# Layer 0 attention of a small audio tower: scores and values on four 64 by 64 tiles

## The chip, the cores and the metric

The kernel runs on one core of a Trainium2 chip. The metric is the device time of one execution in microseconds, here the median of three runs. One further execution was recorded by the hardware profiler, and every row below is from it. In rows, PE is the TensorE matmul stream, PEld its weight loads, DVE is VectorE, ACT ScalarE, POOL GpSimd and SP SyncE.

## The reference, cut to what matters

The input is 64 sequences of 15 tokens (960 tokens) with 256 features. Layer 0's attention has 16 key and value heads of 64 features, and two query heads for each of them. A token sees itself and the earlier tokens of its own sequence; a bias grows with the distance and has its own slope for each query head.

```python
q, k, v = split(layernorm(h) @ W_qkv)        # 32 query heads, 16 key/value heads, 64 features each
s = (q @ k.T) * 64**-0.5 + slope[head] * (key_pos - query_pos)   # other sequences, later keys: masked
h = h + (softmax(s) @ v) @ W_out
```

Before it stands a token projection, after it a mixture of eight experts, a second attention with heads of 16, and a quantised feed-forward; none of these is changed.

## The kernel before, in words

All arithmetic of the attention is fp32, and each fp32 matmul appears as two records in the trace (a transposition as one). Four sequences make a group of 60 tokens (`GRP`), so that there are 16 groups, in two halves `c` of 8 groups (480 tokens, `TC`). The eight passes of a loop over `i` each handle two key heads (`r` = 0, 1) with their two query heads (`hq` = 0, 1). Each engine's work is written out by hand as a queue of its own (`pair`), and semaphores join the queues.

PE's order in a pass is: project k and q of half 0 (`project_qk`, L447); turn the probabilities of the half before (`turn_probs`, L479); scores of half 0 (`scores`, L457); output projection of the last pass's half 0 (`project_out`, L504); product with values of its half 1 (`weigh_values`, L490); project the values (`values`, L467); then the same for half 1, without `values`. So a product comes between an output projection and a projection. The first pass has no output projections, and after the loop the last half's probabilities, products and projections follow alone.

Scores take, for a group, the queries of both heads as weights: 128 partitions are the 64 features of two key heads, 120 columns the 60 queries of two query heads. The moving operand `kB` holds the keys of both heads block-diagonally, with zeros elsewhere, so that one matmul gives 120 by 120 scores: rows are query head and query, columns key head and key. Each half of 8 groups fills two PSUM banks (four groups each); each bank has its own increment of `s_done`. VectorE adds the mask from PSUM into `sc` (L1080), one addition for a bank, takes the maximum (L1085), subtracts it (L1087); ScalarE exponentiates (L853); VectorE sums and inverts (L1092, L1094); GpSimd multiplies (L1504). PE turns each group's 120 by 128 probabilities, and ScalarE copies them to `pT` (L849). The product takes `vB` as weights, also block-diagonal (two heads' keys by two heads' features), with 120 moving columns. ScalarE copies each of its two banks to `oT` (L874), for the output projection; VectorE adds that to `h` (L1114). ScalarE copies keys and queries out of PSUM (L835, L840), and ScalarE and VectorE the values (L863, L1104). GpSimd zeroes `kB`, `vB` and the pads of `sc` once ahead of the loop. SP's queue loads the next pass's weights when this pass's projections are done (L367), and the expert weights of the next stage behind them.

Other places that the rows show: layer 1's attention has scores on tiles of 32 rows by 64 columns (L728) and products on tiles of 128 rows by 32 columns (L755); the experts' first matmuls run as pairs on tiles of 128 by 64 (L595, L598), with six transpositions of 128 columns between them (L613); L265 has 120 columns of weights and one moving column; L273 are filler matmuls.

Of the kernel before, what the change touches and what calls it, by code (L numbers as in the profile page):

```python
# [9 lines left out]
ALU = mybir.AluOpType  # L10
ACT = mybir.ActivationFunctionType
AX = mybir.AxisListType
# [38 lines left out]
def build(nc, a, out):  # L51

    ctx = ExitStack()
    with ctx:
# [24 lines left out]
        QT_AT, KT_AT, PT_AT, V_AT, OT_AT, S_AT = 0, 1920, 2880, 3840, 5888, 7808  # L79
# [17 lines left out]
        w_out = cut(WOUT_AT, 512).rearrange("p (h n) -> p h n", h=2)  # L97
# [104 lines left out]
        keys_zeroed = sem("keys_zeroed")  # L202
# [9 lines left out]
        wo_done = sem("wo_done")  # L212
        route_in, route_const_in, rows_stored = sem("route_in"), sem("route_const_in"), sem("rows_stored")
# [127 lines left out]
        def _(sp):  # L341
# [7 lines left out]
            sp.dma_start(mask0[0:120], a["mask0"]).then_inc(mask0_in, 16)  # L349
# [61 lines left out]
        def _(pe):  # L411
# [60 lines left out]
            def turn_probs(n, c, first=False):  # L472
                pe.wait_ge(prob_set, n + 1)
                for b in range(2):
# [1200 lines left out]
```

## Time and profile before

| | |
|---|---|
| median of three runs | 658.05 us (657.71 to 661.8) |
| profiled execution | 662.74 us, of which the span is 659.8 |
| TensorE busy in the span | 586.7 us (89%) |
| VectorE, ScalarE, GpSimd busy | 331.4, 243.8, 98.9 us |
| mean granted TensorE clock | 0.935 of 2.4 GHz |

The busy share counts time in which an engine has at least one instruction under way; matmuls overlap in the array, so that a record lasts longer than the distance from its start to the next one's start. Distances between starts tell what a group of matmuls costs.

### The profile page before, as it was taken

The numbers are of one execution on the slowest core, as the hardware profiler recorded it, in microseconds if no ns is written. First come the engines' busy times: TensorE is split into PE (matmuls) and PEld (weight loads), VectorE is DVE, ScalarE is ACT, GpSimd is POOL, SyncE is SP. The second block draws the span as 40 slices with busy tenths as digits, with TensorE's granted clock in tenths as the row PEclk, the third lists the DMA queues.
The fourth block names the chain that finished last, engine by engine and source line by source line (L and its number), as shares of the span: only waits on it lengthen the run. The fifth ranks groups of instructions, "written<-read, shape, count | busy, mean of one in ns | idle before, by whom it ended". The sixth has DMA issues, their size and how long they took to land.

```text
span 659.8 us, 10435 instructions
## 1 busy us (share of the span) xinstructions
PE 586.7 (89%) x3854; PEld 385.4 (58%) x3855; DVE 331.4 (50%) x524; ACT 243.8 (37%) x383; POOL 98.9 (15%) x78
## 2 busy tenths in 40 slices
PE   9999999999999998978999999999989984689405
PEld 5766666667667565778455455554547754566202
DVE  1345443444644444345344334444216689865796
ACT  0344444444444443230234333344321263464424
POOL 0111011111112111001022221122130004503000
PEclk9999999999999998987999999999988996599667
DMA  9112224041313310020210100001008000000001
GB/s 311 57 48 121 72 112 169 14 183 32 151 40 143 137 45 16 14 61 16 81 33 32 32 26 21 32 32 32 25 21 250 1 1 1 1 2 1 0 0 60
DMA packets 11407, 40.02 MB, mean 61 GB/s; under 512 B 2041, under 2 KB 5809, under 8 KB 10105
## 3 DMA queue, kind: packets, MB, share of 16 engines
q1 hardware_dynamic: 9561, 34.73, 15.0%
q0 software_dynamic: 1824, 4.98, 2.4%
q8 instruction: 16, 0.26, 0.2%
q14 instruction: 6, 0.05, 0.0%
HBM read 35.25 MB, written 4.46 MB: 60 GB/s over the span
## 4 chain that ended last, share of the span: by engine, by line
PE 42%; issue 39%; DVE 9%; POOL 4%; DMA 3%; ACT 2%; POOLq 0%; SPq 0%; DVEq 0%; ACTq 0%
PE ps L595 12%; PE ps L628 8%; PE ps L273 3%; POOL arena L1504 3%; PE ps L613 2%; PE ps L422 2%; PE ps L698 2%; DVE experts L1328 1%; PE ps L257 1%; DMA arena<-ys 1%; PE ps L504 1%; PE ps L746 1%; PE ps L265 1%; DMA arena<-hs,row_in 1%; PE ps L588 1%
## 5 line engine op out<-in xcount | busy, mean ns | idle before, releaser
L595 PE MATMUL ps<-experts,arena 128*64 x304 | 97.0, 462 | 1.2 <-ACT arena L915 1.2
L598 PE MATMUL ps<-arena 128*64 128x352 f32 x304 | 97.0, 462 | 0.0
L447 PE MATMUL ps<-hn,arena 128*128 128x480 f32 x192 | 83.3, 576 | 1.7 <-ACT arena L835 0.7
L1080 DVE TENSOR_TENSOR arena<-ps,arena 120x480 f32<-120x480 f32 x32 | 21.0, 657 | 91.1 <-PE ps L457 90.5
L595 PEld LDWEIGHTS ps<-experts,arena 128*64 128x64 f32 x304 | 40.0, 137 | 42.0 <-issue 24.4
L628 PE MATMUL ps<-experts,arena 128*64 x228 | 54.8, 392 | 5.4 <-issue 2.5
L1504 POOL TENSOR_TENSOR arena<-arena,stat 120x960 f32<-120x960 f32 x16 | 28.8, 1798 | 196.8 <-DVE stat L1094 196.8
L447 PEld LDWEIGHTS ps<-hn,arena 128*128 128x128 f32 x192 | 34.1, 190 | 40.2 <-issue 25.8
L504 PE MATMUL ps<-arena 128*128 128x480 f32 x128 | 56.1, 583 | 1.0 <-ACT arena L874 0.7
L630 PE MATMUL ps<-hn,arena 128*64 128x256 f32 x228 | 54.9, 392 | 0.0
L273 PE MATMUL ps<-mean_w 128*128 128x128 f32 x318 | 49.8, 322 | 1.1 <-DVE eps L1049 1.1
L273 PEld LDWEIGHTS ps<-mean_w 128*128 128x128 f32 x318 | 47.2, 234 | 3.6 <-issue 2.8
L927 ACT ACTIVATE arena<-ps 128x352 f32<-128x352 f32 x38 | 17.6, 464 | 81.3 <-PE ps L598 81.3
L628 PEld LDWEIGHTS ps<-experts,arena 128*64 128x64 f32 x228 | 30.5, 140 | 23.6 <-issue 11.2
L1250 DVE COPY arena<-experts 128x1408 f32 x38 | 33.7, 888 | 15.2 <-issue 9.2
L598 PEld LDWEIGHTS ps<-arena 128*64 128x64 f32 x304 | 40.0, 137 | 0.0
L853 ACT ACTIVATE arena<-arena 120x960 f32<-120x960 f32 x16 | 16.1, 1004 | 63.7 <-DVE arena L1087 63.6
L1520 POOL DMA_INDIRECT ys<-arena,row_out x19 | 18.8, 987 | 138.0 <-DVE arena L1243 138.0
L504 PEld LDWEIGHTS ps<-arena 128*128 128x128 f32 x128 | 23.7, 195 | 22.9 <-issue 22.0
L490 PEld LDWEIGHTS ps<-arena 128*128 128x128 f32 x256 | 31.0, 192 | 6.4 <-issue 6.4
L1243 DVE TENSOR_SCALAR arena<-ps,slot_gate 128x256 f32<-128x256 f32 x19 | 9.2, 483 | 46.0 <-PE ps L630 46.0
L457 PE MATMUL ps<-arena 128*120 128x120 f32 x256 | 30.9, 273 | 0.7 <-ACT arena L840 0.7
(210 smaller groups left out, 994.0 us busy)
## 6 DMA issues: line engine op xcount, KB each, us to landing
experts<-experts_dram SPq DMA_DIRECT2D x8, 2176.0 KB, 8.6
arena<-w_qkv_dram SPq DMA_DIRECT2D x8, 512.0 KB, 3.6
arena<-w_out_dram SPq DMA_DIRECT2D x8, 256.0 KB, 2.6
arena<-ys SPq DMA_DIRECT2D x4, 480.0 KB, 6.8
experts<-w_up_dram SPq DMA_DIRECT2D x1, 1024.0 KB, 10.6
experts<-w_down_dram SPq DMA_DIRECT2D x1, 1024.0 KB, 12.4
arena<-x_patches_dram SPq DMA_DIRECT2D x2, 480.0 KB, 4.9
arena<-x_patches_dram SPq DMA_DIRECT2D x1, 960.0 KB, 7.4
```

The costliest lines, as they stand in the source:

```text
L273: pe.matmul(bank(b, P), mean_w[:, :], mean_w[:, :], start=True, stop=True)
L447: mm = pe.matmul(bank(banks[n]), w_qkv[:, k, col:col + P], hn[:, k, c * GC:(c + 1) * GC, 0:GRP], start=(k == 0), stop=(k == DK - 1))
L457: mm = pe.matmul(ps[0:2 * GRP, 2 + b, g * 120:(g + 1) * 120], qT[:, c * GC + 4 * b + g, :, :].rearrange("p h q -> p (h q)"), kB[:, 4 * b + ...
L490: mm = pe.matmul(ps[:, 6 + b, g * 120:(g + 1) * 120], vB[:, c * GC + 4 * b + g, :], pT[:, 4 * b + g, :], start=True, stop=True)
L504: mm = pe.matmul(bank(m if last else 4 + m), w_out[:, k, m * P:(m + 1) * P], oT[:, k, c * TC:(c + 1) * TC], start=(k == 0), stop=(k == 1))
L595: pe.matmul(ps[0:HALF, j, 0:FH], x_T[:, b, k, 0:HALF], experts[:, e, k * 2 * F + j * FH:k * 2 * F + (j + 1) * FH], start=(k == 0), stop=(k ...
L598: mm = pe.matmul(ps[HALF:P, j, 0:FH], x_T[:, b, k, HALF:P], up_b[:, k, j * FH:(j + 1) * FH], start=(k == 0), stop=(k == DK - 1))
L628: pe.matmul(ps[0:HALF, 6, 0:D], hid_T[:, b, f, 0:HALF], experts[:, e, W2_AT + f * D:W2_AT + (f + 1) * D], start=(f == 0), stop=(f == 5))
L630: mm = pe.matmul(ps[HALF:P, 6, 0:D], hid_T[:, b, f, HALF:P], down_b[:, f * D:(f + 1) * D], start=(f == 0), stop=(f == 5))
L1080: dve.tensor_tensor(sc[0:120, c, 4 * b:4 * b + 4, :, 0:GRP], ps[0:120, 2 + b, 0:TC].rearrange("p (g r k) -> p g r k", g=4, r=2), mask0[0:1 ...
L1250: dve.tensor_copy(up_b[:, :, part * F:(part + 1) * F], experts[:, e, 0:DK * 2 * F].rearrange("p (k n) -> p k n", k=DK) [:, :, part * F:(pa ...
L1504: pool.tensor_tensor(part, part, stat0[0:120, c, 2, :].unsqueeze(2).broadcast_to([120, 2 * GC, GRP]), ALU.mult).then_inc(prob_set, 1)
```

## The change

Scores and the product with the values run on four tiles of 64 rows by 64 columns: the row half is the key head, the column half the query head. `kT` holds the keys without zeros, `vB` the values without zeros, and `qT` pads each query head from 60 to 64 columns (the pads are zeroed once). The two key heads write different PSUM banks, so a bank now holds one key head for all eight groups, and both banks are ready at the end. Scores have 128 rows, 60 and 4 of padding for each query head, and the softmax runs over 128 partitions. The output projection's weights are put in the matching order. Two semaphores, `scores_begun` and `pv_begun`, are incremented by PE ahead of tiled matmuls; nothing waits for them.

```diff
-        qT = cut(QT_AT, 1920).rearrange("p (g h q) -> p g h q", g=NG, h=2)
-        kB = cut(KT_AT, 960).rearrange("p (g r k) -> p g r k", g=GC, r=2)
+        qT = cut(QT_AT, 2048).rearrange("p (g h q) -> p g h q", g=NG, h=2)
+        kT = cut(KT_AT, 480)
...
-        vB = cut(V_AT, 2048).rearrange("p (g d) -> p g d", g=NG)
-        oT = cut(OT_AT, 1920).rearrange("p (h t) -> p h t", h=2)
+        vB = cut(V_AT, 1024).rearrange("p (g d) -> p g d", g=NG)
+        oT = cut(OT_AT, 1920).rearrange("p (r t) -> p r t", r=2)
...
             def scores(i, c, first):
                 pe.wait_ge(qk_copied, 6 * i + 3 * c + 3)
-                for b in range(2):
-                    if not (first and c == 0):
-                        pe.wait_ge(s_masked, 4 * i + 2 * c - 1 + b)
-                    for g in range(4):
-                        mm = pe.matmul(ps[0:2 * GRP, 2 + b, g * 120:(g + 1) * 120],
-                                       qT[:, c * GC + 4 * b + g, :, :].rearrange("p h q -> p (h q)"),
-                                       kB[:, 4 * b + g, :, :].rearrange("p r k -> p (r k)"), start=True, stop=True)
-                    mm.then_inc(s_done, 1)
+                if first and c == 0:
+                    pe.wait_ge(q_zeroed, 1)
+                else:
+                    pe.wait_ge(s_masked, 4 * i + 2 * c)
+                pe.sem_inc(scores_begun, 1)
+                for g in range(GC):
+                    for r in range(2):
+                        for hq in range(2):
+                            mm = pe.matmul(ps[GP * hq:GP * (hq + 1), 2 + r, g * GRP:(g + 1) * GRP],
+                                           qT[HD0 * r:HD0 * (r + 1), c * GC + g, hq, :],
+                                           kT[HD0 * r:HD0 * (r + 1), g * GRP:(g + 1) * GRP], start=True, stop=True)
+                        if g == GC - 1:
+                            mm.then_inc(s_done, 1)
...
-                        mm = pe.transpose(ps[:, 4 + b, g * 120:(g + 1) * 120],
-                                          sc[0:120, c, 4 * b + g, :, :], ident[0:120, 0:120])
+                        mm = pe.transpose(ps[:, 4 + b, g * P:(g + 1) * P], sc[:, c, 4 * b + g, :, :], ident[:, :])
                     mm.then_inc(t_done, 1)
 
             def weigh_values(i, n, c, first=False):
                 pe.wait_ge(v_copied[c], i + 1)
-                for b in range(2):
-                    pe.wait_ge(pt_copied, 2 * n + b + 1)
-                    if not first:
-                        pe.wait_ge(ot_copied, 2 * n - 1 + b)
-                    for g in range(4):
-                        mm = pe.matmul(ps[:, 6 + b, g * 120:(g + 1) * 120], vB[:, c * GC + 4 * b + g, :],
-                                       pT[:, 4 * b + g, :], start=True, stop=True)
-                    mm.then_inc(pv_done, 1)
+                if not first:
+                    pe.wait_ge(ot_copied, 2 * n)
+                for g in range(GC):
+                    if g % 4 == 0:
+                        pe.wait_ge(pt_copied, 2 * n + g // 4 + 1)
+                        pe.sem_inc(pv_begun, 1)
+                    for r in range(2):
+                        for hq in range(2):
+                            mm = pe.matmul(ps[64 * hq:64 * hq + 64, 6 + r, g * GRP:(g + 1) * GRP],
+                                           vB[64 * r:64 * r + 64, c * GC + g, :],
+                                           pT[64 * r:64 * r + 64, g, hq * GRP:(hq + 1) * GRP], start=True, stop=True)
+                        if g == GC - 1:
+                            mm.then_inc(pv_done, 1)
...
-                        for r in range(2):
-                            ins = act.activation(kB[HD0 * r:HD0 * (r + 1), :, r, :],
-                                                 ps[HD0 * r:HD0 * (r + 1), banks[n], 0:TC]
-                                                 .rearrange("p (g k) -> p g k", g=GC), ACT.Copy)
-                        ins.then_inc(qk_copied, 1)
+                        act.activation(kT, bank(banks[n]), ACT.Copy).then_inc(qk_copied, 1)
...
-                    act.activation(pT[:, 4 * b:4 * b + 4, :], bank(4 + b), ACT.Copy).then_inc(pt_copied, 1)
+                    act.activation(pT[:, 4 * b:4 * b + 4, :].rearrange("p g (h q) -> p g h q", h=2),
+                                   ps[:, 4 + b, :].rearrange("p (g h q) -> p g h q", g=4, h=2)[:, :, :, 0:GRP],
+                                   ACT.Copy).then_inc(pt_copied, 1)
...
             def copy_out(n, c):
-                for b in range(2):
-
-                    act.wait_ge(pv_done, 2 * n + b + 1)
-                    t0 = c * TC + b * 4 * GRP
-                    act.activation(oT[:, :, t0:t0 + 4 * GRP].rearrange("p h (g q) -> p g h q", g=4),
-                                   bank(6 + b).rearrange("p (g h q) -> p g h q", g=4, h=2),
-                                   ACT.Copy).then_inc(ot_copied, 1)
+                for r in range(2):
+                    act.wait_ge(pv_done, 2 * n + r + 1)
+                    act.activation(oT[:, r, c * TC:(c + 1) * TC], bank(6 + r), ACT.Copy).then_inc(ot_copied, 1)
...
-                for b in range(2):
-                    dve.wait_ge(s_done, 2 * n + b + 1)
+                for r in range(2):
+                    dve.wait_ge(s_done, 2 * n + r + 1)
                     dve.tensor_tensor(
-                        sc[0:120, c, 4 * b:4 * b + 4, :, 0:GRP],
-                        ps[0:120, 2 + b, 0:TC].rearrange("p (g r k) -> p g r k", g=4, r=2),
-                        mask0[0:120, i, :, :].unsqueeze(1).broadcast_to([120, 4, 2, GRP]), ALU.add).then_inc(s_masked, 1)
+                        sc[:, c, :, r, 0:GRP], bank(2 + r).rearrange("p (g k) -> p g k", g=GC),
+                        mask0[:, i, r, :].unsqueeze(1).broadcast_to([P, GC, GRP]), ALU.add).then_inc(s_masked, 1)
...
-            pool.memset(kB, 0.0).then_inc(keys_zeroed, 1)
+            pool.memset(qT[:, :, :, GRP:GP], 0.0).then_inc(q_zeroed, 1)
             pool.wait_ge(hn_set, 2)
-            pool.memset(vB, 0.0).then_inc(blocks_zeroed, 1)
             pool.memset(sc[:, :, :, :, GRP:GP], 0.0).then_inc(blocks_zeroed, 1)
```

The other softmax operations read and write `sc` and `stat0` on 128 partitions where they had 120, and the copies of the values write `vB` without the block offset.

## Rows read from the trace of the kernel before

**Rows 1.** The page's first part: busy time, share of the span, instructions.

```profile
PE 586.7 (89%) x3854; PEld 385.4 (58%) x3855; DVE 331.4 (50%) x524; ACT 243.8 (37%) x383; POOL 98.9 (15%) x78
```

**Rows 2.** Windows: length, busy PE, PEld, DVE, ACT, POOL, granted clock, DMA.

```profile
154.00:183.00 29.00, 28.89 (x153) 19.50 (x152) 13.90 (x20) 12.01 (x22) 3.40 (x3) 1.00 0.28 104
```

**Rows 3.** PE's timeline, half a pass: start, us to the last end, group.

```profile
160.74 0.99 PE L479 MATMUL ps<-ident,arena 120*128 120x120 f32 x8
161.64 1.93 PE L457 MATMUL ps<-arena 128*120 128x120 f32 x16
163.41 3.39 PE L504 MATMUL ps<-arena 128*128 128x480 f32 x8
166.64 1.94 PE L490 MATMUL ps<-arena 128*128 128x120 f32 x16
168.41 5.00 PE L447 MATMUL ps<-hn,arena 128*128 128x480 f32 x12
173.25 0.99 PE L479 MATMUL ps<-ident,arena 120*128 120x120 f32 x8
```

**Rows 4.** SP's timeline: the load of the next pass's q, k, v weights.

```profile
161.08 0.33 SPq L367 DMA_DIRECT2D arena<-w_qkv_dram  x1
...
190.26 0.33 SPq L367 DMA_DIRECT2D arena<-w_qkv_dram  x1
```

**Rows 5.** Waits from 66 to 241 us: total, times, longest.

```profile
PEld ps L447 <- DVE arena L1104: 5.3, 6, 0.9
```

**Rows 6.** Timeline of all engines: the softmax chain's second mask addition and its end.

```profile
163.61 0.66 DVE L1080 TENSOR_TENSOR arena<-ps,arena 120x480 f32<-120x480 f32 x1 [0.18 <-PE ps L457]
...
169.23 1.80 POOL L1504 TENSOR_TENSOR arena<-arena,stat 120x960 f32<-120x960 f32 x1 [14.86 <-DVE stat L1094]
```

**Rows 7.** PE's timeline in layer 1's attention: tiled scores, tiled product, what follows.

```profile
539.71 1.16 PE L728 MATMUL ps<-experts 32*64 32x120 f32 x64 [1.57 <-DVE experts L1360]
540.80 2.94 PE L273 MATMUL ps<-mean_w 128*128 128x128 f32 x24
...
586.36 1.05 PE L755 MATMUL ps<-experts 128*32 128x60 f32 x64 [0.73 <-issue]
587.33 1.09 PE L746 MATMUL ps<-ident,arena 128*128 128x128 f32 x8
```

**Rows 8.** PE's timeline: matmuls of one moving column, and what follows.

```profile
602.20 1.84 PE L265 MATMUL ps<-mean_w,arena 128*120 128x1 f32 x16
603.90 1.14 PE L273 MATMUL ps<-mean_w 128*128 128x128 f32 x8
```

**Rows 9.** PE's timeline in the expert stage: tiled, whole, tiled again.

```profile
411.68 0.46 PE L595 MATMUL ps<-experts,arena 128*64 x1
...
411.98 0.46 PE L595 MATMUL ps<-experts,arena 128*64 x1
...
412.38 0.87 PE L613 MATMUL ps<-ident,arena 128*128 128x128 f32 x6
413.18 0.51 PE L595 MATMUL ps<-experts,arena 128*64 x1
...
413.53 0.46 PE L595 MATMUL ps<-experts,arena 128*64 x1
```

**Rows 10.** One line's instructions: semaphore waits in PE's sequencer, ns min/median/max.

```profile
L640 PEldq EVENT_SEMAPHORE  x16: 51/51/51, 327.1 to 463.0; - x16
```

**Rows 11.** The page's DMA issues: KB each, us from issue to landing.

```profile
arena<-w_qkv_dram SPq DMA_DIRECT2D x8, 512.0 KB, 3.6
```

**Rows 12.** PE's timeline in the first passes: the projection that waits.

```profile
54.81 1.88 PE L447 MATMUL ps<-hn,arena 128*128 128x480 f32 x4 [0.72 <-ACT arena L835]
```

**Rows 13.** Timeline of all engines after the loop.

```profile
258.62 1.04 PE L479 MATMUL ps<-ident,arena 120*128 120x120 f32 x8 [2.51 <-POOL arena L1504]
...
266.97 0.57 ACT L874 ACTIVATE arena<-ps 128x480 f32<-128x480 f32 x1 [0.32 <-PE ps L490]
267.59 3.49 PE L504 MATMUL ps<-arena 128*128 128x480 f32 x8 [0.66 <-ACT arena L874]
```

More of the change, by code:

```diff
@@ L212, in build @@
         wo_done = sem("wo_done")
+        pv_begun, scores_begun = sem("pv_begun"), sem("scores_begun")
         route_in, route_const_in, rows_stored = sem("route_in"), sem("route_const_in"), sem("rows_stored")
@@ L829, in copy_qk @@
                     if n == 0:
-                        if first and c == 0:
-                            act.wait_ge(keys_zeroed, 1)
-                        else:
+                        if not (first and c == 0):
                             act.wait_ge(s_done, 4 * i + 2 * c)
-                        for r in range(2):
-                            ins = act.activation(kB[HD0 * r:HD0 * (r + 1), :, r, :],
-                                                 ps[HD0 * r:HD0 * (r + 1), banks[n], 0:TC]
-                                                 .rearrange("p (g k) -> p g k", g=GC), ACT.Copy)
-                        ins.then_inc(qk_copied, 1)
+                        act.activation(kT, bank(banks[n]), ACT.Copy).then_inc(qk_copied, 1)
                     else:
-                        act.activation(qT[:, c * GC:(c + 1) * GC, n - 1, :],
+                        act.activation(qT[:, c * GC:(c + 1) * GC, n - 1, 0:GRP],
                                        bank(banks[n]).rearrange("p (g q) -> p g q", g=GC), ACT.Copy,
@@ L848, in copy_probs @@
                         act.wait_ge(pv_done, 2 * n)
-                    act.activation(pT[:, 4 * b:4 * b + 4, :], bank(4 + b), ACT.Copy).then_inc(pt_copied, 1)
+                    act.activation(pT[:, 4 * b:4 * b + 4, :].rearrange("p g (h q) -> p g h q", h=2),
+                                   ps[:, 4 + b, :].rearrange("p (g h q) -> p g h q", g=4, h=2)[:, :, :, 0:GRP],
+                                   ACT.Copy).then_inc(pt_copied, 1)
             def exps(i, c):
                 act.wait_ge(s_less, 2 * i + c + 1)
-                act.activation(sc[0:120, c, :, :, 0:GRP], sc[0:120, c, :, :, 0:GRP], ACT.Exp).then_inc(exp_done, 1)
+                act.activation(sc[:, c, :, :, 0:GRP], sc[:, c, :, :, 0:GRP], ACT.Exp).then_inc(exp_done, 1)
             def copy_values(i, first):
                 act.wait_ge(v_done, 2 * i + 1)
-                if first:
-                    act.wait_ge(blocks_zeroed, 1)
-                else:
+                if not first:
                     act.wait_ge(pv_done, 4 * i - 2)
@@ L863, in copy_values @@
                         ins = act.activation(
-                            vB[64 * r:64 * r + 64, half:8:2, 64 * r:64 * r + 64],
+                            vB[64 * r:64 * r + 64, half:8:2, :],
                             ps[64 * half:64 * half + 64, 1, 0:512].rearrange("p (t r d) -> p t r d", t=4, r=2)[:, :, r, :],
@@ L1091, in sums @@
                 dve.wait_ge(exp_done, n + 1)
-                dve.tensor_reduce(stat0[0:120, c, 1, :], rows(c), AX.X, ALU.add).then_inc(sum_done, 1)
+                dve.tensor_reduce(stat0[:, c, 1, :], rows(c), AX.X, ALU.add).then_inc(sum_done, 1)
                 dve.wait_ge(sum_done, n + 1)
-                dve.reciprocal(stat0[0:120, c, 2, :], stat0[0:120, c, 1, :]).then_inc(rec_done, 1)
+                dve.reciprocal(stat0[:, c, 2, :], stat0[:, c, 1, :]).then_inc(rec_done, 1)
             def copy_values(i, first):
                 dve.wait_ge(v_done, 2 * i + 2)
-                if first:
-                    dve.wait_ge(blocks_zeroed, 1)
-                else:
+                if not first:
                     dve.wait_ge(pv_done, 4 * i)
@@ L1104, in copy_values @@
                         ins = dve.tensor_copy(
-                            vB[64 * r:64 * r + 64, 8 + half:16:2, 64 * r:64 * r + 64],
+                            vB[64 * r:64 * r + 64, 8 + half:16:2, :],
                             ps[64 * half:64 * half + 64, 0, 0:512].rearrange("p (t r d) -> p t r d", t=4, r=2)[:, :, r, :])
@@ L1592, in layer0_mask @@
     rel = (t[None, :] - t[:, None]).astype(np.float32)
-    m = np.empty((2, GRP, 16, GRP), np.float32)
+    m = np.zeros((2, GP, 16, GRP), np.float32)
     for hq in range(2):
         for kv in range(16):
-            m[hq, :, kv, :] = np.where(seen, slopes[2 * kv + hq] * rel, np.float32(-1e30))
-    return m.reshape(120, 8, 2, GRP)
+            m[hq, 0:GRP, kv, :] = np.where(seen, slopes[2 * kv + hq] * rel, np.float32(-1e30))
+    return m.reshape(P, 8, 2, GRP)
 def layer1_masks():
```

22 lines of the change are left out of this document (11 added, 11 removed).

## The prediction

> **What bounds the kernel now.** I read the page's busy shares first [rows 1], then one stage, because shares are averages over stages. The change touches only layer 0's attention, some 240 us. In a window of 29 us inside it TensorE (PE) is busy for 28.89 us, VectorE for half and ScalarE for less, at a granted clock of 1.00, the 2.4 GHz level [rows 2]. Each pass of the loop over eight head pairs repeats this. The order of PE's work over a pass comes from its timeline [rows 3]: projections of q and k, turning the probabilities, scores, output projection, product with the values, and (in one half of the pass) the values. Each group starts as the one before ends. The reader should see two equal blocks there: scores from 161.64 to 163.41 and the product from 166.64 to 168.41, 1.77 us each, sixteen records for eight matmuls (fp32 gives two records each). A pass has two of each, 7.1 of its 29.2 us (161.08 to 190.26 on SP's queue [rows 4]). The one regular stall is in the projection that waits for VectorE's copies of the values, at most 0.9 us a pass [rows 5]; the change leaves it. So in the steady passes PE sets the end, and what PE saves counts, until the softmax chain or a weight load comes too late.
>
> The softmax chain runs beside PE. After scores end at 163.41 the second mask addition starts at 163.61, and GpSimd's multiplication ends at 169.23 + 1.80 = 171.03; PE wants the result at 173.25 [rows 3, 6]. That is 2.2 us in hand. The other half has more, since the values lie in it.
>
> **The blocks, step by step.** Now a block has 8 groups, each one 128-row matmul with 120 moving columns, half of whose products are with zeros. After it has 8 groups of four matmuls on four 64 by 64 tiles, each 60 columns: 64 records for 16, in 16 rounds of four. If the four run together, a round streams 60 columns where a record streamed 120.
>
> No row of before has a 64 by 64 tile, so I bound a round. The nearest by size is layer 1's product with values: 64 records of 60 columns on four tiles of 128 by 32 take 587.33 - 586.36 = 0.97 us, 61 ns a round of four [rows 7]. The nearest by load is layer 1's scores: 64 records on 32 by 64 tiles take 540.80 - 539.71 = 1.09 us [rows 7], with 120 columns in eight tiles; if what counts is records, that is 68 ns for four. Loading weights is the other candidate: matmuls of one column on 120-column weights come every (603.90 - 602.20) / 16 = 106 ns [rows 8], so a 64-column load is an estimated 106 x 64/120 = 57 ns, if loads of different tiles overlap. The lower end is half of that 106, 53 ns, for a round of half the columns. I take 61, the row nearest in columns and records, with the ends 53 and 68: 0.97 us a block, 0.85 to 1.09.
>
> The array must also change from whole to tiled and back. In the expert stage, tiled matmuls normally follow each other by 0.30 us (411.68, 411.98). From the last one to the first transposition is 0.40; the six transpositions take 413.18 - 412.38 = 0.80 where eight of the attention's take 0.90, so six would take 0.675; the first tiled step afterwards takes 0.35 [rows 3, 9]. Excess 0.10 + 0.13 + 0.05 = 0.28 us for out and in together.
>
> The product: 0.97 + 0.28 = 1.25 in place of 1.77, saving 0.52. The scores: the same, plus the new semaphore increment, which stands behind the wait for the copied q where nothing is queued ahead. Its price isn't shown; a semaphore wait alone on PE's queue takes 0.051 us [rows 10], and I take 0.05. Below zero I exclude, since it adds an instruction and removes none; above, it could drain the array, worth one switch, 0.14 to 0.28. So 1.30, saving 0.47. In the product the two increments stand behind waits that are long met, and if they are handled ahead of the array, as the 0.051 us waits in the expert stage seem to be, the 3.2 us output projection before them hides them: nothing. Without that cover they cost what a drain does.
>
> The transpositions grow from 120 to 128 columns: 0.90 x 8/120 = 0.06 us per half. One half thus saves 0.47 + 0.52 - 0.06 = 0.93 us, **0.93 x 2 in a steady pass**.
>
> **What lies beside.** Key copies become one activation for two; the block-diagonal zeroes go; pads are zeroed once before the loop. All of this is off PE's path, and I cost it at nothing. The mask additions, maxima, exponentials and multiplication keep their elements per partition, with 128 partitions for 120, so the same time. But both score banks are now ready only at the block's end, so the first mask addition, 0.66 us, no longer hides under the second half. The block ends about 0.47 earlier against 0.66 more behind it: counted from its start the chain stays within 0.2 us of what it was. PE's way to the turning shrinks by 0.47 + 0.52, so the 2.2 us in hand become about 1.1. Likewise both copies of the product's output now follow the block; PE doesn't need them for a projection of 3.2 us or more, except in the last pass. On SP's queue, the q, k and v weights are issued at 161.08, land 3.6 us later, and are wanted at 168.41 [rows 3, 4, 11]: 3.7 us in hand, 2.7 after. The expert weights behind them move earlier by as much and are wanted only in the next stage.
>
> **Where the sum holds.** The first pass lacks the cover: its second turning is late because the projection at 54.81 waits for the key copy, ScalarE's copies being behind the exponential [rows 12]. There I count no gain; the shorter key copy may pay for the later mask. In the tail PE waits for GpSimd until 258.62, and the last projection at 267.59 for the last copy [rows 13]; the scores' gain is used up by the chain, and the product's (0.52) by its copy (0.57). So 13 of 16 halves gain: seven with the product of the pass before, six of the second kind. **13 x 0.93 = 12.1 us.** The profiled execution took 662.74 us (span 659.8 and 2.9 around it), 4.7 above the median of the runs; from it I would get 650.6, and from the median 658.05 the same difference gives **646.0**.
>
> **Rivals.** *The two column tiles of a row group don't overlap* (or the four run as pairs, so that the change doesn't do what it says). Place: each round of a block. Then two loads, or two streams, follow each other: 2 x 57 = 114 ns a round, 1.82 us a block, 2.10 with the switch against 1.77 for the product and 2.15 for the scores, +0.77 with the transpositions; 13 halves give 10.0, and the four exposed blocks of head and tail some 1.5: **669.6, slower**. The saving of 0.93 over 32 rounds is 29 ns, so it decides from 90 ns a round. For it: with 64 columns the load is as long as the stream, so nothing hides it twice. Against it: layer 1's product has four column tiles on one row group at 61 ns, and layer 1's scores two loads of 64 columns per row group in every round of eight at 136 ns, where 120 columns alone take 106 to 111 [rows 3, 7, 8]. The Trainium skill, TensorE: Matmul & The Clock Gate, "Part 3: Packing small matmuls", says that a weight load overlaps with matmuls in flight only where the row group differs, which would make this rival true here, with the 669.6 above. By that rule layer 1's four column tiles could not share a round; the trace disagrees, for narrower loads. I leave it 0.13.
>
> *The increments act as barriers.* Each empties the array, at 0.14 to 0.28 us; three a half less the 0.05 counted are 0.37 to 0.79, times 13 is 4.8 to 10.3: **651 to 656**, say 653.5. For it: nothing in the trace shows an increment alone on PE's queue. Against it: semaphore waits there cost nothing visible [rows 10]. 0.18.
>
> *The softmax chain takes PE's place.* From 1.1 us more on the chain the turning waits; if strided masks and copies took 2.1 more, eight passes would lose 8: **654**. Against it: the same element counts per partition. 0.05.
>
> **How the numbers follow.** The forecast has 0.62; 0.02 are left for other mishaps. Its own range: blocks at 0.85 give 26 x 0.12 = 3.1 less, 642.9; at 1.09, 649.1; head and tail each 0.5 either way. The range 642 to 660 takes in the barriers, and leaves out the slower rival and a little below, under 0.2. A change of 1%, 6.6 us, is about what separates a change from none here, with runs before from 657.71 to 661.8. Faster by over 1% (below 651.5): nearly all of the forecast, a third of the barriers, a part of the chain: 0.67. Slower by as much: the overlap rival and a little, 0.14. Same: 0.19.
>
> **What would show it.** In the timeline the blocks of scores and product should be 64 records in about 1.25 us from first start to the next group's first start; a pass should take 27.3 us for 29.2; the turning should find its data ready; PE should still be busy throughout at clock 1.00. Blocks of 2.1 us mean the first rival, a gap in the middle of the product, at its second increment, the second, and idle PE before the turning, released by GpSimd, the third. The prediction is wrong on size if a switch costs other than 0.28, and in kind if the granted clock falls inside the passes.

## The result and the profile after

The changed kernel takes 648.93 us, the median of 4 runs (648.01 to 649.87), against 657.88 for the kernel before (4 runs, 657.49 to 661.8). The ratio is 0.9843, with a 95% interval of 0.9807 to 0.9878. The prediction was 646.0, in a range of 642 to 660. The profiled execution took 648.74 us, with a span of 646.9.

The page's busy share of TensorE (PE) hardly moves, and the window over one pass in the middle of the loop shows why: PE is still busy there for 27.15 of 27.40 us (28.89 of 29.00 before), at the same clock of 1.00 [rows 1, 2]. The time went out of the work, not out of waits. The page's first part, busy time and share:

```profile
PE 568.4 (88%) x5390; PEld 360.5 (56%) x5391; DVE 329.9 (51%) x524; ACT 231.9 (36%) x367; POOL 96.4 (15%) x77
```

One pass in the view of windows, with the columns of [rows 2]:

```profile
150.70:178.10 27.40, 27.15 (x346) 16.85 (x345) 13.70 (x20) 10.63 (x20) 3.60 (x2) 1.00 0.30 110
```

PE's timeline of the changed kernel over most of a pass answers to [rows 3]. The columns are start, us to the group's last end, engine, line, operation, tile, shapes and count. L485 turns the probabilities, L462 is the scores, L514 the output projection, L498 the product with the values, L448 the projections of q and k, L473 the values. Ends are modelled, so I read distances from start to start.

```profile
154.95 1.04 PE L485 MATMUL ps<-ident,arena 128*128 128x128 f32 x8
155.96 1.16 PE L462 MATMUL ps<-arena 64*64 64x60 f32 x64
157.04 3.49 PE L514 MATMUL ps<-arena 128*128 128x480 f32 x8
160.46 1.16 PE L498 MATMUL ps<-arena 64*64 64x60 f32 x64
161.76 5.09 PE L448 MATMUL ps<-hn,arena 128*128 128x480 f32 x12
166.69 1.04 PE L485 MATMUL ps<-ident,arena 128*128 128x128 f32 x8
167.70 1.16 PE L462 MATMUL ps<-arena 64*64 64x60 f32 x64
168.79 3.49 PE L514 MATMUL ps<-arena 128*128 128x480 f32 x8
172.21 1.16 PE L498 MATMUL ps<-arena 64*64 64x60 f32 x64
173.29 3.84 PE L473 MATMUL ps<-arena,hn 128*128 128x128 f32 x32
```

The scores go from 1.77 to 157.04 - 155.96 = 1.08 us. The product takes 173.29 - 172.21 = 1.08 in one half and 161.76 - 160.46 = 1.30 in the other, where the loop ends. The neighbours grow a little: the output projection 3.42 for 3.23, the turning 1.01 for 0.90, q and k 4.93 for 4.84. In this pass the view shows no wait ahead of any group; in three others it shows 0.17 to 0.20 us without a releaser ahead of the projection of q and k, at the loop's end, which run h below is about.

The softmax chain's last step (GpSimd, L1500) ends at 163.33 + 1.80 = 165.13, and PE wants it at 166.69: 1.56 us in hand. The weights for q, k and v, issued at 155.29 with 3.6 us to landing as before [rows 11], are wanted at 161.76: 2.9 us in hand. The rows are from the timelines of GpSimd and of SP's queue:

```profile
163.33 1.80 POOL L1500 TENSOR_TENSOR arena<-arena,stat 128x960 f32<-128x960 f32 x1 [13.76 <-DVE stat L1093]
...
155.29 0.33 SPq L368 DMA_DIRECT2D arena<-w_qkv_dram  x1
```

In the head there are two new waits, 0.54 us for the first reload of the weights and 0.29 for GpSimd, and the wait for the key copy [rows 12] is longer. In the tail PE still waits for GpSimd and for the last copy [rows 13]. PE's timeline at both ends:

```profile
36.20 1.16 PE L462 MATMUL ps<-arena 64*64 64x60 f32 x64 [0.75 <-ACT arena L844]
...
49.96 3.48 PE L448 MATMUL ps<-hn,arena 128*128 128x480 f32 x8 [0.54 <-DMA arena<-w_qkv_dram]
54.69 1.88 PE L448 MATMUL ps<-hn,arena 128*128 128x480 f32 x4 [1.25 <-ACT arena L842]
56.86 1.09 PE L485 MATMUL ps<-ident,arena 128*128 128x128 f32 x8 [0.29 <-POOL arena L1500]
...
247.45 1.09 PE L485 MATMUL ps<-ident,arena 128*128 128x128 f32 x8 [3.56 <-POOL arena L1500]
...
256.19 3.49 PE L514 MATMUL ps<-arena 128*128 128x480 f32 x8 [1.12 <-ACT arena L876]
259.52 2.98 PE L258 MATMUL ps<-h,mean_w 128*128 128x480 f32 x7
```

The same two ends of the kernel before, its first scores and layer 1's first norm matmul:

```profile
35.28 1.94 PE L457 MATMUL ps<-arena 128*120 128x120 f32 x16 [0.66 <-ACT arena L840]
...
270.92 3.38 PE L257 MATMUL ps<-h,mean_w 128*128 128x480 f32 x8
```

I call the stretch from the first scores to layer 1's first norm matmul the attention stretch. It is 270.92 - 35.28 = 235.64 us before and 259.52 - 36.20 = 223.32 after: **12.32 us less**, where the prediction's sum was 12.1. By parts: head to the second turning 21.24 to 20.66 (-0.58), the passes to the last scores 192.65 to 181.37 (-11.28), tail 21.75 to 21.29 (-0.46). What lies outside the stretch is 424.2 us of the span before and 423.6 after; over all fourteen profiles of this case it runs from 420.8 to 426.3 without regard to the change. So the medians, 9 us apart, can carry some us of that, and the stretch is the finer measure, though each is from one execution (run j shows how far it repeats).

### The profile page after: what moved, and what is told of

It reads as the page before. It is cut to its first block, busy times and chain, and to the rows that moved or that the text cites. A ratio compares the mean times of both kernels' runs of the same rounds, so it can differ in the third digit from the quotient of the medians.

```text
span 646.9 us, 13518 instructions
## 1 busy us (share of the span) xinstructions
PE 568.4 (88%) x5390; PEld 360.5 (56%) x5391; DVE 329.9 (51%) x524; ACT 231.9 (36%) x367; POOL 96.4 (15%) x77
## 3 DMA queue, kind: packets, MB, share of 16 engines
HBM read 35.28 MB, written 4.46 MB: 61 GB/s over the span
## 4 chain that ended last, share of the span: by engine, by line
PE 43%; issue 38%; DVE 10%; POOL 4%; DMA 3%; ACT 2%; POOLq 0%; SPq 0%; DVEq 0%; ACTq 0%
PE ps L605 13%; PE ps L638 8%; PE ps L274 4%; POOL arena L1500 3%; PE ps L623 2%; PE ps L708 2%; PE ps L423 2%; DVE experts L1325 2%; PE ps L258 2%; DMA arena<-ys 1%; PE ps L514 1%; PE ps L266 1%; PE ps L756 1%; PE ps L598 1%; DMA arena<-hs,row_in 1%
## 5 line engine op out<-in xcount | busy, mean ns | idle before, releaser
L448 PE MATMUL ps<-hn,arena 128*128 128x480 f32 x192 | 83.8, 579 | 3.6 <-ACT arena L842 1.2
L1080 DVE TENSOR_TENSOR arena<-ps,arena 128x480 f32<-128x480 f32 x32 | 19.5, 652 | 88.0 <-PE ps L462 88.0
L514 PE MATMUL ps<-arena 128*128 128x480 f32 x128 | 57.4, 593 | 1.4 <-ACT arena L876 1.1
L448 PEld LDWEIGHTS ps<-hn,arena 128*128 128x128 f32 x192 | 34.4, 189 | 42.5 <-issue 32.6
L1500 POOL TENSOR_TENSOR arena<-arena,stat 128x960 f32<-128x960 f32 x16 | 28.8, 1798 | 186.5 <-DVE stat L1093 186.5
L859 ACT ACTIVATE arena<-arena 128x960 f32<-128x960 f32 x16 | 16.1, 1004 | 63.1 <-DVE arena L1086 63.1
L514 PEld LDWEIGHTS ps<-arena 128*128 128x128 f32 x128 | 23.7, 195 | 24.1 <-issue 21.9
L473 PE MATMUL ps<-arena,hn 128*128 128x128 f32 x256 | 30.7, 278 | 0.0
L844 ACT ACTIVATE arena<-ps 128x480 f32<-128x480 f32 x32 | 18.3, 571 | 34.7 <-PE ps L448 34.7
```

The lines of the kernel that those rows point to most:

```text
L448: mm = pe.matmul(bank(banks[n]), w_qkv[:, k, col:col + P], hn[:, k, c * GC:(c + 1) * GC, 0:GRP], start=(k == 0), stop=(k == DK - 1))
L473: mm = pe.matmul(ps[:, 1 - vb, t * P:(t + 1) * P], hn[:, k, 8 * vb + 2 * t:8 * vb + 2 * t + 2, :], w_qkv[:, k, 3 * P:4 * P], start=(k == 0 ...
L514: mm = pe.matmul(bank(m if last else 4 + m), w_out[:, k, m * P:(m + 1) * P], oT[:, k, c * TC:(c + 1) * TC], start=(k == 0), stop=(k == 1))
L1080: dve.tensor_tensor(sc[:, c, :, r, 0:GRP], bank(2 + r).rearrange("p (g k) -> p g k", g=GC), mask0[:, i, r, :].unsqueeze(1).broadcast_to([P ...
L1500: pool.tensor_tensor(part, part, stat0[:, c, 2, :].unsqueeze(2).broadcast_to([P, 2 * GC, GRP]), ALU.mult).then_inc(prob_set, 1)
```

## The experiments

**Theory:** PE bounds the passes, and each block's gain is the shorter block less the change of the array from whole to tiled and back. **Rivals:** column tiles of a row group exclude each other; the increments act as barriers; order and instruction supply matter as much as the tiles. All times are medians; the steady pass is the distance from one start of the values to the next, in the middle of the loop.

Each ratio is against runs of the kernel before on the same chip as that run; a kernel with a single run has none. The span, the stretch and the pass are those of the one profiled execution.

| kernel | us (runs) | ratio to before, 95% | span | attention stretch | steady pass |
|---|---|---|---|---|---|
| before | 657.88 (4) | | 659.8 | 235.64 | 29.18 |
| after | 648.93 (4) | 0.9843, 0.9807 to 0.9878 | 646.9 | 223.32 | 27.43 |
| a, scores alone | 651.25 (4) | 0.9879, 0.9805 to 0.9954 | 649.5 | 228.73 | 28.22 |
| b, product alone | 655.18 (10) | 0.9934, 0.9896 to 0.9971 | 655.5 | 230.20 | 28.38 |
| c, more increments | 667.91 (2) | 1.0111, 0.9982 to 1.024 | 666.3 | 239.96 | 29.65 |
| d, blocks adjacent | 647.19 (5) | 0.9802, 0.9743 to 0.9861 | 649.0 | 223.72 | 26.71 |
| e, one tile at a time | 682.21 (1) | | 680.3 | 256.92 | 31.83 |
| f, column pairs | 661.45 (1) | | 659.6 | 234.98 | 28.91 |
| g, row pairs | 663.26 (1) | | 661.4 | 236.19 | 28.91 |
| h, loop end moved | 648.99 (4) | 0.9823, 0.9756 to 0.989 | 647.4 | 222.56 | 27.22 |
| i, adjacent and tail | 643.38 (6) | 0.9757, 0.9717 to 0.9797 | 639.8 | 217.25 | 26.72 |
| j, before again | 662.5 (10) | 1.0019, 0.9984 to 1.0054 | 661.9 | 236.61 | 29.18 |
| k, half the columns | 648.47 (1) | | 646.7 | 222.45 | 27.37 |
| l, d again | 645.27 (4) | 0.9794, 0.9731 to 0.9857 | 643.4 | 219.81 | 26.72 |

**a and b, each half of the change alone.** In a the product keeps its form of before, in b the scores do, with all that feeds and drains them.

```
# a: product as before (b: the scores instead)
-  mm = pe.matmul(ps[64 * hq:64 * hq + 64, 6 + r, g * GRP:(g + 1) * GRP], vB[64 * r:64 * r + 64, ...], ...)
+  mm = pe.matmul(ps[:, 6 + b, g * 120:(g + 1) * 120], vB[:, c * GC + 4 * b + g, :], pT[:, 4 * b + g, :], ...)
```

> Scores on four 64 by 64 tiles and the padded softmax as in the changed kernel; the product with the values as before (block-diagonal values, 120 moving columns). Theory: the parts add, each pays its own change of the array's mode. From the trace of the changed kernel, turning plus scores take 2.09 us for 2.67, and the output projection behind them 3.42 for 3.23: 0.39 a half, so a pass takes 28.4 us (29.2 before, 27.4 with both) and the kernel about 5 us less than before, 653. Rival: the tiles pay only where the queue is well ahead of the array, as in the product; then scores alone give under 2 us, 656 or more.

> The product on four 64 by 64 tiles as in the changed kernel; scores as before (120 rows, block-diagonal keys). Theory: the product's blocks take 1.08 us (before the values) and 1.30 (before the projections) for 1.77, and the group behind them 0.1 more: a pass takes 28.2 us, the kernel about 6.3 us less than before, 651.5. With the scores alone the two gains add up to the 1.75 us a pass of the whole change within 0.15. Rival: the two parts share something (a mode change, the queue), and the sum misses by over 0.3 us a pass.

PE's timeline of a, from the turning to the product, then of b, the output projection and the product of each half:

```profile
156.59 1.04 PE L485 MATMUL ps<-ident,arena 128*128 128x128 f32 x8
157.59 1.16 PE L462 MATMUL ps<-arena 64*64 64x60 f32 x64
...
162.01 1.94 PE L495 MATMUL ps<-arena 128*128 128x120 f32 x16
```

```profile
161.62 3.39 PE L510 MATMUL ps<-arena 128*128 128x480 f32 x8
164.95 1.16 PE L494 MATMUL ps<-arena 64*64 64x60 f32 x64
...
171.17 0.99 PE L480 MATMUL ps<-ident,arena 120*128 120x120 f32 x8
...
173.85 3.39 PE L510 MATMUL ps<-arena 128*128 128x480 f32 x8
177.17 1.16 PE L494 MATMUL ps<-arena 64*64 64x60 f32 x64
...
182.03 5.47 PE L448 MATMUL ps<-hn,arena 128*128 128x480 f32 x12
```

In a, turning, scores and output projection take 162.01 - 156.59 = 5.42 us for 5.90 before (0.90 + 1.77 + 3.23): 0.48 less a half, 0.96 a pass, as the passes say (29.18 to 28.22). In b, output projection, product and projections take 171.17 - 161.62 = 9.55 for 9.84 [rows 3] in the half with the loop's end, 0.29 less, and with the values 182.03 - 173.85 = 8.18 for 184.61 - 175.93 = 8.68 before in the other, 0.50 less; the pass gets 0.80 shorter. The two passes' savings add to 1.76 where both together save 1.75, and the stretch's 6.91 and 5.44 to 12.35 where both save 12.32 (closer than the tails repeat, as j shows). The two halves of the change are independent, which is what a bound by PE asks for; with a softmax chain or a load taking over they would not add.

**h, the loop's end moved.** The product of the first half, which was the last thing in the loop's body, is put first in it; the second pass is written out ahead of the loop, so that the order of PE's work stays.

```
-                weigh_values(i, 2 * i, 0, first)     # at the end of pair(i)
...
+            with pe.Fori(2, NPAIR) as i:
+                weigh_values(i - 1, 2 * i - 2, 0)
                 pair(i)
```

> The changed kernel with the loop's end moved ahead of the second product, so that the branch follows an output projection and not a tiled block. The order of the work is the same. Theory: the product before the projections takes 1.30 us where the other takes 1.08 because the branch stands right behind 128 short instructions, with the queue no longer ahead; moved, both take 1.08 and a pass 27.2, in all 1.3 us less. Rival: the 0.2 us are the projection's own start from tiled mode (480 columns against 128); then nothing changes.

PE's timeline of h, that product and what follows:

```profile
159.13 1.16 PE L498 MATMUL ps<-arena 64*64 64x60 f32 x64
160.22 5.10 PE L448 MATMUL ps<-hn,arena 128*128 128x480 f32 x12
```

The same product now takes 160.22 - 159.13 = 1.09 for 1.30, and the pass 27.22 for 27.43. The projection still follows a tiled block, so its own start isn't the cause, and the 0.21 were the loop's end: it stands behind 64 short matmuls. The kernel before had the same end behind sixteen longer ones, where the product takes 1.77 us with it [rows 3] and 180.94 - 179.16 = 1.78 without. The passes together get 1.37 us shorter (181.37 to 180.00 from the second turning to the last scores) for 1.3 expected; the stretch gains only 0.76, its tail being 0.80 longer, and the whole time doesn't resolve it (648.99 against 648.93).

**e, f and g, which tiles overlap.** The scores' 64 records are the same; only their order changes: e finishes one tile before the next, f takes the two column tiles of a row group in turn, g the two row groups of a column tile.

```
-  for g in range(GC):  for r in range(2):  for hq in range(2):     # after
+  for r in range(2):   for hq in range(2): for g in range(GC):     # e
+  for r in range(2):   for g in range(GC): for hq in range(2):     # f
+  for hq in range(2):  for g in range(GC): for r in range(2):      # g
```

> The changed kernel with the scores' matmuls in another order: all eight groups on one tile, then on the next. The product stays. Theory: the gain is the overlap of four tiles; one tile alone is bound by its own loads of 64 columns at 58 ns a record, so 64 records take 3.7 us and each scores block 2.65 us more, some 40 us in all. Rival: the gain is that 60 columns move where 120 did and the zeros are gone; then the order doesn't matter and a block stays at 1.08.

> The changed kernel with the scores in the order that alternates only between the two column tiles of one row group (first all groups of one key head, then of the other). Theory: column tiles overlap like row tiles, loads too: 32 rounds of two at 58 ns, 1.87 us, the block 2.0 us. Rival (the skill's rule that a load overlaps only with another row group's matmuls): no overlap, 3.7 us.

> The changed kernel with the scores in the order that alternates only between the two row tiles of one column half (first all groups of one query head, then of the other). Theory: 32 rounds of two at 58 ns, the block 2.0 us, the same as for column pairs. Rival (overlap only between row groups): 2.0 us here and 3.7 for column pairs; or, if the reverse holds, 3.7 here.

The scores' start and the next group's, in e, f and g:

```profile
174.19 3.36 PE L462 MATMUL ps<-arena 64*64 64x60 f32 x64
177.49 3.49 PE L513 MATMUL ps<-arena 128*128 128x480 f32 x8
```

```profile
173.80 1.90 PE L462 MATMUL ps<-arena 64*64 64x60 f32 x64
175.64 3.49 PE L513 MATMUL ps<-arena 128*128 128x480 f32 x8
```

```profile
174.88 1.90 PE L462 MATMUL ps<-arena 64*64 64x60 f32 x64
176.72 3.49 PE L514 MATMUL ps<-arena 128*128 128x480 f32 x8
```

The blocks take 3.30, 1.84 and 1.84 us for the 1.08 of four tiles. One tile at a time gives 3.30 / 64 = 52 ns a record, so a 64 by 64 matmul is no gain by itself: e is slower than the kernel before. Two at a time give 58 ns a pair, four 68 ns a round (all from start to start, with the way out of the tiling in them). So one record takes 52 ns and each further tile in a round adds 5 to 6 ns, up to the four tried here, and column neighbours overlap as fully as row neighbours. This ends the first rival at its root. The blocks came out shorter than forecast (3.7 us for one tile, 2.0 for pairs); e's forecast rested on 58 ns for a record on its own tile. The Trainium skill, TensorE: Matmul & The Clock Gate, "Part 3: Packing small matmuls", lets a weight load overlap only with matmuls of another row group; by that rule f would have been as slow as e, and it is as fast as g. The measurement decides.

**k, half the columns.** Each matmul of the scores streams 30 key columns for 60; the scores of the other 30 keys of each group are left out.

```
-  kT[HD0 * r:HD0 * (r + 1), g * GRP:(g + 1) * GRP]
+  kT[HD0 * r:HD0 * (r + 1), g * GRP:g * GRP + GRP // 2]
```

> The scores' four matmuls of a round stream 30 key columns for 60, with the same loads and the same number of instructions; the scores of the other 30 keys of each group are left out. It asks what sets the 58 ns of a tiled round (64 records in 1.09 us with entry). If the moving columns do, the scores' block falls to about 0.6 us and the pass from 27.43 to about 26.5. If loads or the number of records do, it stays at 1.09 and the pass at 27.4.

PE's timeline of k, the scores and what follows:

```profile
166.75 1.13 PE L462 MATMUL ps<-arena 64*64 64x30 f32 x64
167.82 3.49 PE L514 MATMUL ps<-arena 128*128 128x480 f32 x8
```

The block takes 1.07 us where 60 columns take 1.08: the moving columns don't set it. On one tile the rate of records doesn't either, since four tiles run at 17 ns a record and one tile at 52; what is left there is a record's fixed time on its own tile, the load of its weights or something as constant. For the round of four, a limit on the rate of records is not excluded: layer 1's 64 records take 0.97 us on four tiles and 1.09 on eight [rows 7], 15 to 17 ns a record as here, though a round of eight, with 120 columns, then takes 136 ns. No run here varied the number of records or the width of the load, so these stay unseparated.

**c, more increments.** Each of the new semaphore increments on PE's queue is made five times.

```
                 pe.sem_inc(scores_begun, 1)
+                pe.sem_inc(scores_begun, 1)    # four more; the same for pv_begun
```

> The changed kernel with each of the semaphore increments ahead of tiled matmuls made five times instead of once. Theory: an increment costs PE's sequencer 0.05 to 0.1 us and the array nothing as long as the queue is ahead; so scores, whose increment follows a wait just met, lose 0.2 to 0.4 us a block, the product nothing at its start and little in its middle: 3 to 8 us in all. Rival: each increment empties the array, 0.14 us or more, four more at three places a half: 1.7 us a half, 25 us in all, with a gap of 0.5 us in the middle of each product.

PE's timeline of c: turning and scores, then the product in its two parts and what follows.

```profile
163.81 1.04 PE L489 MATMUL ps<-ident,arena 128*128 128x128 f32 x8
165.45 1.16 PE L466 MATMUL ps<-arena 64*64 64x60 f32 x64 [0.60 <-issue]
...
169.96 0.69 PE L506 MATMUL ps<-arena 64*64 64x60 f32 x32
171.00 0.69 PE L506 MATMUL ps<-arena 64*64 64x60 f32 x32 [0.35 <-issue]
171.72 5.09 PE L448 MATMUL ps<-hn,arena 128*128 128x480 f32 x12
```

Turning to scores goes from 1.01 to 165.45 - 163.81 = 1.64: 0.63 for four more, 0.16 each where nothing covers them. The product goes from 1.30 to 1.76, 0.46 for eight more; the gap in its middle is the four at its second wait, some 0.12 each, while the four at its start stand behind the output projection and show none. The stretch grows by 239.96 - 223.32 = 16.6 us, where the theory had 3 to 8 and the rival 25, so neither price was right. An increment that PE waits on costs two to three times the 0.05 that I took; whether the first of them also empties the array isn't told by four more behind it. The change itself pays little of this: it has at most 0.11 in all between turning and scores (1.01 for 0.90, of which the wider transpositions were put at 0.06), and nothing in the middle of the product, whose 1.08 equals the scores'.

**d, l and i, tiled blocks next to each other.** The output projection is moved behind the product, so that scores and product follow each other and the array changes its tiling half as often. i does the same in the tail.

```
                 scores(i, 0, first)
-                    project_out(i - 1, 2 * i - 2, 0)
                     weigh_values(i - 1, 2 * i - 1, 1)
+                    project_out(i - 1, 2 * i - 2, 0)
# i, after the loop:
             turn_probs(2 * NPAIR - 1, 1)
-            project_out(NPAIR - 1, 2 * NPAIR - 2, 0)
             weigh_values(NPAIR - 1, 2 * NPAIR - 1, 1)
+            project_out(NPAIR - 1, 2 * NPAIR - 2, 0)
```

> The changed kernel with the product directly behind the scores and the output projection after both, in each half of a pass. Theory: what the blocks cost beyond their 16 rounds is the change of mode, 0.28 us for in and out, and one in and out a half goes away; the 0.2 us that the product's block costs more at the loop's end also goes, since a long projection stands there now. A pass takes 27.4 - 0.56 - 0.2 = 26.6 us, the kernel 5 us less than the changed one, 644. Rival: the output projection is what hid the wait for the probabilities' copies, or the later addition to h holds the softmax chain back; then PE idles before the product or the turning by as much, and the time stays within 1.5 us of the changed kernel's.

The steady pass is 26.71, of which 0.21 is the loop's end, no longer behind short matmuls; against h it is 0.51 for two changes out and in saved, 0.25 each. PE's timeline of a steady half of d, with 1.04 us for the scores (1.03 in some halves), 1.09 for the product and 3.32 for the output projection:

```profile
105.09 1.16 PE L462 MATMUL ps<-arena 64*64 64x60 f32 x64
106.13 1.16 PE L498 MATMUL ps<-arena 64*64 64x60 f32 x64
107.22 3.49 PE L514 MATMUL ps<-arena 128*128 128x480 f32 x8
110.54 4.99 PE L448 MATMUL ps<-hn,arena 128*128 128x480 f32 x12
```

But one pass of d took 31.48. Its timeline shows PE stopping inside a product:

```profile
74.66 0.99 PE L498 MATMUL ps<-arena 64*64 64x60 f32 x50
78.42 0.45 PE L498 MATMUL ps<-arena 64*64 64x60 f32 x14 [2.77 <-issue]
78.80 5.14 PE L514 MATMUL ps<-arena 128*128 128x480 f32 x8
83.77 4.99 PE L448 MATMUL ps<-hn,arena 128*128 128x480 f32 x12
```

The window over the output projection behind the stop, in d, with a granted clock of 0.66:

```profile
78.80:83.77 4.97, 4.97 (x13) 2.26 (x9) 0.66 (x1) 1.56 (x3) 0.00 (x0) 0.66 0.00 0
```

The stop falls in the first time through the loop, with an instruction transfer in the same microseconds. Two runs tell whether it belongs to the order:

> The order of d (scores and product next to each other) with the same in the tail: the last two output projections both behind the last product. Theory (each change of the array between whole and tiled costs about 0.1 us in and 0.1 out; the rest of PE's work unchanged): a steady pass of 26.7 us for the 27.43 of the changed kernel; in the tail the last product's copy is then covered by an output projection of 3.4 us, so the wait of 1.12 us ahead of the last projection goes, or becomes a wait of the earlier one that is no longer: attention from first scores to layer 1 in 223.3 - 7 x 0.72 - 1.1 = 217.2 us, if PE doesn't stop inside the second product of the loop's first pass as it did for 2.8 us in d's profile (with 1.9 us more for the output projection behind it). Rival (the stop belongs to this order: two tiled blocks in a row, 512 short instructions, are read faster than the loop's first pass can fetch them): the first pass takes 31.5 us again, attention 222 us, as the changed kernel.

> The kernel of d unchanged, profiled a second time, since i with the same loop had no stop in its first passes. Theory (the stop of 2.8 us in d's second pass is a late instruction fetch in one execution and no property of the order): no stop, second pass 26.7 us, attention in 223.7 - 4.8 = 218.9 us. Rival (the stop belongs to d's code, whose instructions lie elsewhere than those of i): second pass 31.5 us again, attention 223.7.

Neither i nor l stops: their second passes are 26.72 and 26.73. So neither the order nor d's code makes it every time; one of three profiles of this loop has it and none of the eleven others, which leaves open whether the order makes it likelier. That a late instruction fetch made it is not shown. Between 70 and 80 us the DMA views of i and l have two transfers on instruction queue q8, some 5 us apart, and d's has one, inside the stop, which fits; but the changed kernel also has only one there and doesn't stop.

l's stretch is 219.81 us for 218.9 expected, with a tail 0.83 longer than d's. The last output projections of i, now one group, and layer 1's first matmul:

```profile
246.47 6.99 PE L514 MATMUL ps<-arena 128*128 128x480 f32 x16
253.29 3.38 PE L258 MATMUL ps<-h,mean_w 128*128 128x480 f32 x8
```

The wait of 1.12 us for the last copy is gone, covered by an output projection that had been spent too early, and the stretch is 253.29 - 36.04 = 217.25 us for the 217.2 expected. That closeness is partly luck: the passes gave 4.61 for 5.04 and the tail 1.46 for 1.1. i is the fastest kernel of the case: 643.38 us, and its ratio's interval lies just below that of the change.

**j, the kernel before again.**

> The kernel before, unchanged, profiled a second time. Theory (the attention part is steady from run to run, and what moves the whole time by some us lies outside it): first scores to layer 1 in 235.6 us within 0.5, a steady pass of 29.18, while the span may lie anywhere from 655 to 661. Rival (the 12.3 us that the two traces show is partly chance): the attention part differs from 235.6 by a us or more.

The passes repeat to 0.01 us (29.18), but the stretch is 0.97 longer, all of it in the tail. The windows from PE's wait for GpSimd to layer 1, of before:

```profile
258.62:270.92 12.30, 11.30 (x41) 6.41 (x42) 1.97 (x3) 3.66 (x6) 0.00 (x0) 0.86 0.00 0
```

And of j:

```profile
259.34:272.61 13.27, 12.61 (x41) 7.44 (x42) 1.97 (x3) 3.77 (x6) 0.00 (x0) 0.76 0.00 0
```

The same 41 matmul records take 13.27 us for 12.30, at a granted clock of 0.76 for 0.86, behind a wait of 2.51 us in both. So the theory held for the passes and failed for the tail, and a difference of half a microsecond in a tail is no evidence. The change's 12.32 us stands well clear of it: against j it would be 13.29.

## Why the prediction was right

The forecast, its direction and its mechanism held. By its steps:

- **PE sets the end of the steady passes.** Right. PE is busy 27.15 of 27.40 us after, and the savings of a and b add up to the whole within 0.03 us.
- **A block of four tiles with its switch, 1.25 us.** Right within 0.04. In d, where the next block is tiled too, the scores take 1.04 us, for the 0.97 forecast, and the change out and in, put at 0.28 from [rows 9], is 0.25 by d against h: 1.29. The 0.28 was itself too high by its own method: the six transpositions have 128 columns and the attention's 120, so six would take 0.72 and not 0.675, which leaves 0.23. Two small misses in opposite directions partly hide each other here. The switch lands in the groups beside the block, which is why the block itself shows 1.08. The product's saving was put at 0.52 and is 0.50 in b's half without the loop's end.
- **The reason for the round's length** was wrong where it rested on columns. I took 61 ns from the row nearest in columns and records; k shows that columns don't count, and a round takes 65 ns (1.04 us in d). The figure scaled from the weight load, 57, doesn't fit as it stands: e has a record on one tile every 52 ns, and the round of four is longer than 57. The 68 for a limit by records stood in the text too and isn't excluded.
- **The scores, 0.47 saved less 0.06 for the turning.** Too cautious by 0.07: a saves 0.48 net a half for the 0.41 forecast.
- **The product's other half** is where the sum was too large: 0.29 for 0.52. The term left out is the loop's end, 0.21 a pass, which h gives back. The pass thus saved 1.75 for 1.86.
- **13 halves, 12.1 us.** The passes gave 11.28. The 0.8 missing are chiefly the six loop ends (1.3 us), set off in part by the scores (0.07 x 13 = 0.9). The other 0.4 to 0.5 are in the timelines: the product's remaining 0.02 in each half (0.3), the turning of a fourteenth half in the stretch measured (0.1), and three early passes of 27.45 to 27.48 us for 27.43 (0.1).
- **Head and tail, no gain.** The trace has 1.04 less. The head's 0.58 is net of a wait of 0.54 for the first reload of the weights and one of 0.29 for GpSimd, which the prediction didn't see. The tail's 0.46 is inside what j shows for the same kernel, so it may be chance. The passes gave 0.8 too little and the ends 1.0 too much; that these cancel to 12.3 for 12.1 is luck.
- **The softmax chain** keeps 1.56 us in hand where 1.1 was forecast, and the weights 2.9 for 2.7. Neither came to the front, so the third rival had no place.
- **The increments** were right in the product and too cheap where exposed: 0.16 each beyond the first, against 0.05. The one that the change has ahead of the scores isn't seen in their sum, and no run leaves it out.
- **From 12.1 to 646.0** the sum was taken off the median of before. The trace agrees with the sum; the medians moved by 8.95, with an interval of the ratio that covers 646 (657.88 x 0.9807 = 645.2). The 3 us between the two are put down to the rest of the kernel, where the profiles spread over 5.5 us; the runs behind the medians have no trace, so this is argued and not shown.

## What to carry to other kernels

Small matmuls on different tiles of the array overlap: here a round of four costs about 1.3 times one (65 to 68 ns for 52), so write the order so that consecutive matmuls fill all tiles. Don't stretch that rule: layer 1's rounds of eight, with 120 columns, take 136 ns [rows 7]. Put tiled blocks next to each other (0.25 us for each change out and in saved), keep a loop's end away from many short instructions (0.21 us), and keep one long matmul group unspent for the wait at the end. Check a sum by PE's timeline over the stretch that changed: here the rest of the span moved by up to 5.5 us between profiles.

## What the runs showed of the hardware

- Column tiles of one row group overlap as fully as row groups do: 1.84 us for 64 records in either pairing, 3.30 on one tile, 1.08 on four.
- Half the moving columns change a tiled block of 64 records by 0.01 us (30 columns 1.07, 60 columns 1.08).
- A loop's end costs 0.21 us behind 64 short matmuls (1.30 for 1.09), and nothing to be seen behind sixteen longer ones.
- Each of four further semaphore increments on PE's queue costs 0.16 us ahead of the scores (0.63 in all) and some 0.12 in the middle of the product (0.46), two to three times the 0.051 of its record; behind an output projection of 3.42 us four show nothing.
- After PE stood for 2.51 us in the tail the same 41 matmuls ran at a granted clock of 0.86 in one execution and 0.76 in another, 0.97 us apart; after a stop of 2.77 us in d the mean clock behind it was 0.66, part of the stretch at the 1.2 GHz level, and an output projection took 83.77 - 78.80 = 4.97 us for 3.32.
